# Sums of the inner level formed in the down stage instead of being stored: one kernel of an attention-like layer and a gated network, on 8 cores

### What is the reference?

```python
xn = layernorm(x)                       # x: 4 x 4096 x 2048
# first branch: a product, a scan over positions, a product
xp = einsum('btd,ed->bte', xn, W_in)
dt = softplus(einsum('btd,hd->bth', xp, W_dt) + b_dt)
a  = exp(dt[..., None] * -exp(log_A))
ys = associative_scan(combine, (a, xp.reshape(B, T, H, hd)), axis=1)
y1 = einsum('btd,ed->bte', ys.reshape(B, T, D), W_out)
# second branch, int8 weights with a scale for each column
gate = silu((xn @ w_gate) * s_gate)     # 2048 -> 8192
up   = (xn @ w_up) * s_up
y2   = ((gate * up) @ w_down) * s_down  # 8192 -> 2048
return x + y1 + y2
```

### Which lines change?

The gate stage stores only the four plain blocks of F for each outer sum; the four VectorE operations that formed the inner sums there go (`dve_inner`), and the buffers shrink from 7 to 4 blocks. The down stage loads four whole blocks of F for each outer product (28 blocks of 2 MB, in halves) into four buffers, and VectorE forms four F sums in place beside the four weight sums. Sums on both sides now follow one order of the inner products, in which the third product needs one F sum and one weight sum. Weight blocks that need no cast are loaded by SyncE's queue, those that are cast from int8 (`qi` 1 and 4, and the first) by GpSimd's. One outer accumulator takes the place of two, the outer products come in another order, and 96 accumulating output transfers take the place of 64 (32 of them in `qi` 5). The core of the diff:

```diff
-ORD_Q = (0, 1, 5, 6, 3, 4, 2)
-ORD_R = (0, 1, 5, 6, 4, 3, 2)
-OUT_Q = {1: (0, 0), 4: (1, 0), 5: (1, 1), 6: (0, 1)}
-BLK = {1: (0, 0), 4: (1, 1), 5: (1, 0), 6: (0, 1)}
+ORD_Q = (0, 1, 5, 4, 2, 6, 3)
+BLK = ((0, 0), (1, 0), (1, 1), (0, 1))
+BLK_K = (1, 4, 5, 6)
+F_OF = (0, 1, 2, 3, 2, 0, 1)
+W_OF = (0, 1, 2, 1, 0, 2, 3)
+OUT_Q = {1: ((0, 0, 1),), 2: ((1, 0, 1),), 4: ((0, 1, 1),), 5: ((1, 0, 0), (1, 1, 1)), 6: ((1, 0, 0),)}
...
+def f_slots(qi):
     b = [0, 1, 2, 3]
     for _ in range(qi):
-        b = [b[2], b[0], b[1], b[3]]
+        b = [b[3], b[2], b[0], b[1]]
...
-    FB = [at(f"FB{i}", 155648 + 14336 * i, [P, 2, 7, QW], F16) for i in range(2)]
-    SO = [at(f"SO{i}", 184320 + 7168 * i, [P, 7, QW], F16) for i in range(2)]
+    FB = [at(f"FB{i}", 155648 + 8192 * i, [P, 2, 4, QW], F16) for i in range(2)]
+    SO = [at(f"SO{i}", 188416 + 4096 * i, [P, 4, QW], F16) for i in range(2)]
...
-    F_b = [at(f"F{i}", 172032 + 8192 * i, [P, 8, QW], F16) for i in range(3)]
-    F_b.append(at("F3", 81920, [P, 8, QW], F16))
+    Fs = [at("Fs0", 172032, [P, 16, QW], F16), at("Fs1", 0, [P, 16, QW], F16),
+          at("Fs2", 16384, [P, 16, QW], F16), at("Fs3", 81920, [P, 16, QW], F16)]
...
-    acc_a = at("acc_a", 0, [P, 2, 2, 4, QW], F32)
-    acc_b = at("acc_b", 32768, [P, 2, 2, 4, QW], F32)
-    vA = at("vA", 65536, [P, 4, QW], F32)
-    vB = at("vB", 73728, [P, 4, QW], F32)
-    sdb = at("sdb", 90112, [P, DM], F32)
+    acc = [at("acc0", 65536, [P, 2, 4, QW], F32), at("acc1", 32768, [P, 2, 4, QW], F32)]
...
-                base = set_b if k in (1, 3, 5) else set_a
-                W = Wb[b[(0, 1, 0, 2, 0, 1, 3)[k]]]
-                if k == 0:
-                    TE.wait_ge(s_wl[b[0]], 64 * (qi + 1))
-                elif k == 1:
-                    TE.wait_ge(s_wl[b[1]], 64 * (qi + 1))
+                base = set_b if k in (1, 2, 3) else set_a
+                F, W = Fs[f[F_OF[k]]], Wb[w[W_OF[k]]]
+                fresh = k in (0, 1, 2)
+                if k in (0, 1, 3):
+                    TE.wait_ge(s_F[f[k]], 32 * (qi + 1))
+                if k < 2:
+                    w_landed(TE, qi, w[k])
                 elif k == 2:
-                    TE.wait_ge(s_wv, 4 * qi + 2)
+                    TE.wait_ge(s_fv, 4 * qi + 1)
+                    TE.wait_ge(s_wv, 4 * qi + 1)
+                elif k == 3:
+                    TE.wait_ge(s_wv, 4 * qi + 3)
                 elif k == 4:
+                    TE.wait_ge(s_fv, 4 * qi + 2)
+                elif k == 5:
+                    TE.wait_ge(s_fv, 4 * qi + 3)
                     TE.wait_ge(s_wv, 4 * qi + 4)
-                fresh = k in (0, 1, 3)
-                TE.wait_ge(s_F[2 * p % 4], 16 * (2 * p // 4 + 1))
+                else:
+                    TE.wait_ge(s_fv, 4 * qi + 4)
...
-    def dve_inner(i):
-        fb = FB[i % 2]
-        VE.wait_ge(s_f, 4 * i + 4)
-        vchain(VE.tensor_add(out=fb[:, :, 4, :], in0=fb[:, :, 6, :], in1=fb[:, :, 3, :]))
-        VE.tensor_sub(out=fb[:, :, 6, :], in0=fb[:, :, 0, :], in1=fb[:, :, 6, :])
-        vchain(VE.tensor_sub(out=fb[:, :, 5, :], in0=fb[:, :, 4, :], in1=fb[:, :, 0, :]))
-        VE.tensor_sub(out=fb[:, :, 2, :], in0=fb[:, :, 1, :], in1=fb[:, :, 5, :]).then_inc(s_fin, 1)
-
...
+    def w_landed(eng, qi, slot):
+        cast = [x for x in range(qi + 1) if (ORD_Q[x] < 3) == (ORD_Q[qi] < 3)]
+        eng.wait_ge((s_wc if ORD_Q[qi] < 3 else s_wl)[slot], 32 * len(cast))
+    def dve_S3_T3(qi):
+        w, f = w_slots(qi), f_slots(qi)
+        VE.wait_ge(s_F[f[0]], 32 * (qi + 1))
+        VE.wait_ge(s_F[f[2]], 32 * (qi + 1))
+        VE.tensor_sub(out=Fs[f[2]][:, :, :], in0=Fs[f[0]][:, :, :],
+                      in1=Fs[f[2]][:, :, :]).then_inc(s_fv, 1)
+        w_landed(VE, qi, w[2])
+        w_landed(VE, qi, w[3])
+        VE.tensor_sub(out=Wb[w[2]][:, :, :], in0=Wb[w[3]][:, :, :],
+                      in1=Wb[w[2]][:, :, :]).then_inc(s_wv, 1)
+    def dve_T2(qi):
+        w = w_slots(qi)
+        VE.wait_ge(s_d, 28 * qi + 4)
+        VE.wait_ge(s_wv, 4 * qi + 1)
+        VE.tensor_add(out=Wb[w[0]][:, :, :], in0=Wb[w[2]][:, :, :],
+                      in1=Wb[w[0]][:, :, :]).then_inc(s_wv, 1)
+    def dve_T4(qi):
+        w = w_slots(qi)
+        VE.wait_ge(s_d, 28 * qi + 8)
+        VE.wait_ge(s_wv, 4 * qi + 2)
+        VE.tensor_sub(out=Wb[w[1]][:, :, :], in0=Wb[w[1]][:, :, :],
+                      in1=Wb[w[0]][:, :, :]).then_inc(s_wv, 1)
+    def dve_S2_S1_T1_S4(qi):
+        w, f = w_slots(qi), f_slots(qi)
+        VE.wait_ge(s_d, 28 * qi + 12)
+        VE.wait_ge(s_F[f[3]], 32 * (qi + 1))
+        VE.wait_ge(s_fv, 4 * qi + 1)
+        VE.tensor_sub(out=Fs[f[2]][:, :, :], in0=Fs[f[3]][:, :, :],
+                      in1=Fs[f[2]][:, :, :]).then_inc(s_fv, 1)
+        VE.wait_ge(s_fv, 4 * qi + 2)
+        VE.tensor_add(out=Fs[f[0]][:, :, :], in0=Fs[f[0]][:, :, :],
+                      in1=Fs[f[2]][:, :, :]).then_inc(s_fv, 1)
+        VE.tensor_sub(out=Wb[w[2]][:, :, :], in0=Wb[w[3]][:, :, :],
+                      in1=Wb[w[0]][:, :, :]).then_inc(s_wv, 1)
+        VE.tensor_sub(out=Fs[f[1]][:, :, :], in0=Fs[f[1]][:, :, :],
+                      in1=Fs[f[2]][:, :, :]).then_inc(s_fv, 1)
+    def dve_buf(n):
+        if n < 4:
+            VE.wait_ge(s_ot[n], 16 * 16)
+        elif n >= NOT:
+            VE.wait_ge(s_oy[n % NOT], 16 * (n // NOT))
+        return ot[n % NOT][:, :]
+    def dve_store(n, src):
+        col = out_tile(n)[1]
+        VE.tensor_mul(out=ot[n % NOT][:, :], in0=src, in1=sdb[:, col:col + QW]).then_inc(s_o, 1)
...
             elif qi == 5:
-                VE.tensor_add(out=aa, in0=aa, in1=src)
-                vchain(VE.tensor_add(out=buf, in0=ab, in1=src))
-                VE.engine_nop().then_inc(s_rd, 1)
-            elif qi:
-                vchain(VE.tensor_add(out=buf, in0=ab if qi == 4 else aa, in1=src))
-                VE.engine_nop().then_inc(s_rd, 1)
-            if qi in OUT_Q:
-                dve_out(o)
+                buf = dve_buf(n)
+                dve_store(n, src)
...
+        elif qi == 5:
+            buf = dve_buf(n)
+            dve_store(n, v)
+            buf = dve_buf(n + 1)
+            VE.tensor_add(out=buf, in0=a, in1=v).then_inc(s_us, 1)
+            VE.wait_ge(s_us, 12 * qi + 4 * j + t + 1)
+            dve_store(n + 1, buf)
...
     def dve_down():
+        VE.wait_ge(s_sd, 16)
+        vchain(VE.tensor_scalar(out=sdb[:, :], in0=sdb[:, :], scalar1=isc[:, 0:1],
+                                scalar2=None, op0=ALU.mult))
         for qi in range(7):
-            for k in range(7):
-                if k in (0, 1, 2, 3):
-                    dve_wops(qi, k)
-                if qi == 0 and k == 0:
-                    VE.wait_ge(s_sd, 16)
-                    vchain(VE.tensor_scalar(out=sdb[:, :], in0=sdb[:, :], scalar1=isc[:, 0:1],
-                                            scalar2=None, op0=ALU.mult))
-                if k in (1, 4, 5, 6) and not (qi == 0 and k == 6):
-                    for t in range(4):
-                        dve_tile(qi, k, t)
-                elif qi == 0 and k == 6:
-                    VE.wait_ge(s_q0c, 4)
-                    VE.engine_nop().then_inc(s_rd, 4)
+            dve_S3_T3(qi)
+            dve_T2(qi)
+            for t in range(4):
+                dve_tile(qi, 0, t)
+            dve_T4(qi)
+            dve_S2_S1_T1_S4(qi)
+            for j in (1, 2, 3):
+                for t in range(4 if j < 3 or qi else 0):
+                    dve_tile(qi, j, t)
...
+    def w_free(eng, qi, role):
+        eng.wait_ge(s_d, 28 * qi + 16 + 4 * role)
+        if role == 1:
+            eng.wait_ge(s_wv, 4 * qi + 4)
...
     def pool_down():
         for i in range(4):
             GP.wait_ge(s_ot[i], 16 * 16)
         for qi in range(7):
-            if qi in OUT_Q:
-                for t in range(4):
-                    pool_y(qi, 1, t)
-            if qi < 6:
-                for role in range(2):
-                    for c in range(4):
+            if qi < 6 and ORD_Q[qi + 1] < 3:
+                for role in range(4):
+                    for c in range(2):
                         pool_W(qi + 1, role, c)
-                pool_W(qi + 1, 2, 0)
-                pool_W(qi + 1, 2, 1)
-            if qi in OUT_Q:
-                for t in range(4):
-                    pool_y(qi, 4, t)
-            if qi < 6:
-                pool_W(qi + 1, 2, 2)
-                pool_W(qi + 1, 2, 3)
-                for c in range(4):
-                    pool_W(qi + 1, 3, c)
-            if qi in OUT_Q:
-                for k in (5, 6):
-                    for t in range(4):
-                        pool_y(qi, k, t)
+            for n, o in enumerate(OUTS):
+                if o[0] == qi:
+                    pool_y(n)
         for i in range(NOT):
-            GP.wait_ge(s_oy[i], 16 * len(range(i, 64, NOT)))
+            GP.wait_ge(s_oy[i], 16 * len(range(i, len(OUTS), NOT)))
...
+    def sp_F(qi, role, c):
+        slot = f_slots(qi)[role]
```

(229 more changed lines are left out.)

47 lines of the change are left out of this document (10 added, 37 removed).

### Where does the old version spend its time?

One profiled execution on the slowest core, in us unless ns is written; L12 is line 12 of the kernel. 1 busy time (PEld: TensorE's weight loads), 2 busy tenths in 40 slices (PEclk: granted clock), 3 DMA queues, 4 the chain that ended last, 5 costly groups with the idle time before them and its releaser, 6 DMA issues.

```text
span 2858.0 us, 35603 instructions; the slowest of 8 cores (2829.9 to 2858.0 us)
## 1 busy us (share of the span) xinstructions
PE 2758.8 (97%) x12955; PEld 1257.6 (44%) x12976; DVE 1479.7 (52%) x1703; ACT 696.0 (24%) x810; POOL 209.4 (7%) x357
## 2 busy tenths in 40 slices
PE   5999999999999999999999999999999969999788
PEld 3544444444444444444444444444444434444333
DVE  3332457666666666566656665742231433443453
ACT  3352233333333333333333333210001100100000
POOL 1000000000000000000000000000001020012021
PEclk8999999999999999999999999999999989999899
DMA  9742147679887876676667667779967896688896
GB/s 199 197 151 84 60 116 207 165 177 215 192 198 164 214 179 166 157 194 180 166 159 195 165 164 178 184 237 285 314 202 243 231 245 216 214 257 260 208 272 135
DMA packets 259851, 553.51 MB, mean 194 GB/s; under 512 B 17984, under 2 KB 163680, under 8 KB 235488
## 3 DMA queue, kind: packets, MB, share of 16 engines
q1 hardware_dynamic: 174384, 302.03, 36.2%
q0 software_dynamic: 50832, 167.93, 24.6%
q10 hardware_dynamic: 34464, 81.28, 12.4%
HBM read 324.51 MB, written 205.82 MB: 186 GB/s over the span
## 4 chain that ended last, share of the span: by engine, by line
PE 90%; DMA 6%; DVE 2%; issue 1%; ACT 1%; POOL 0%; ACTq 0%; DVEq 0%; SPq 0%; POOLq 0%
PE ps L372 51%; PE ps L449 11%; PE ps L456 10%; PE ps L308 9%; PE ps L403 8%; DMA Wb<-t_scr 3%; DMA a_s<-dt_scr 2%; PE ps L294 1%; DMA Wb<-wd 1%; PE ps L283 1%; DVE Wb L919 0%; DVE Wb L914 0%; DMA wr<-wgu 0%; DMA xb<-x_full 0%; DVE stat L677 0%
## 5 line engine op out<-in xcount | busy, mean ns | idle before, releaser
L372 PE MATMUL ps<-X,wop 128*128 128x512 f16 x2048 | 453.3, 379 | 4.3 <-ACT sD L569 4.3
L372 PE MATMUL ps<-X,wr 128*128 128x512 f16 x2048 | 452.7, 379 | 0.0
L372 PE MATMUL ps<-T,wop 128*128 128x512 f16 x2048 | 452.5, 379 | 0.0
L449 PE MATMUL ps<-Wb,F 128*128 128x512 f16 x1568 | 353.6, 384 | 46.7 <-DVE Wb L919 46.7
L456 PE MATMUL ps<-Wb,F 128*128 128x512 f16 x1568 | 346.4, 379 | 0.0
L372 PEld LDWEIGHTS ps<-X,wop 128*128 128x128 f16 x2048 | 200.1, 98 | 247.1 <-issue 6.6
L372 PEld LDWEIGHTS ps<-X,wr 128*128 128x128 f16 x2048 | 200.2, 98 | 241.8 <-issue 0.7
L372 PEld LDWEIGHTS ps<-T,wop 128*128 128x128 f16 x2048 | 200.3, 98 | 241.7 <-issue 0.2
L449 PEld LDWEIGHTS ps<-Wb,F 128*128 128x128 f16 x1568 | 154.9, 99 | 237.9 <-issue 57.9
L308 PE MATMUL ps<-X,win 128*128 128x512 f16 x1024 | 234.4, 383 | 1.3 <-ACT X L485 1.3
L456 PEld LDWEIGHTS ps<-Wb,F 128*128 128x128 f16 x1568 | 153.5, 98 | 184.9
(11 more groups left out here) (108 smaller groups left out, 2249.2 us busy)
## 6 DMA issues: line engine op xcount, KB each, us to landing
F<-f_scr SPq DMA_DIRECT2D x98, 1024.0 KB, 7.7
wr<-wgu POOLq DMA_DIRECT2D x64, 1024.0 KB, 11.2
f_scr<-FB SPq DMA_DIRECT2D x64, 896.0 KB, 9.3
f_scr<-SO SPq DMA_DIRECT2D x48, 896.0 KB, 7.2
t_scr<-wt SPq DMA_DIRECT2D x64, 512.0 KB, 8.2
Wb<-t_scr POOLq DMA_DIRECT2D x64, 512.0 KB, 9.3
Wb<-wd POOLq DMA_DIRECT2D x48, 512.0 KB, 8.3
xb<-x_full SPq DMA_DIRECT2D x18, 1024.0 KB, 7.9
```

The costliest lines, as they stand in the source:

```text
L372: inst = TE.matmul(bank(2 * pb + h), lhs[:, kt, :], rhs[:, kt, h * 512:(h + 1) * 512], start=bool(first) and kt == 0, stop=(kt == 7), skip ...
L449: inst = TE.matmul(bank(base + t), F_b[2 * p % 4][:, kt, t * P:(t + 1) * P], W[:, kt, :], start=fresh and kt == 0, stop=False, skip_group_ ...
```

### How long did it take before?

| | before |
|---|---|
| median of 3 runs | 2862.83 us (2857.72 to 3012.11) |
| the profiled execution's own time | 2859.63 us |
| its span on the slowest core (core 2) | 2858.0 us |
| spans of the 8 cores | 2829.9 to 2858.0 us, granted clock 0.987 to 0.991 |
| PE busy | 2758.8 us (97% of the span) |
| DVE busy | 1479.7 us (52%) |
| ACT busy | 696.0 us (24%) |
| DMA | 553.51 MB, mean 194 GB/s |
| down stage, first matmul to the end of the span | 2114.1 to 2858.0 us |
| F loads (`F<-f_scr`) | 98 of 1024 KB, 7.7 us to landing |
| accumulating output transfers (`y_out<-ot`) | 64 of 256 KB, 16.2 us to landing |

### What did the forecast say?

It took TensorE to bound the kernel: 2862.8 - 46.7 (pauses) - 7.7 (slow matmuls) = 2808.4 us; with a remaining pause of 5 to 10 us allowed, it predicted 2814 us, range 2803 to 2845.

### What happened to the run time?

Slower: a run takes 0.65% more time than it did.

The changed kernel is slower by a little: it took 2876.92, 2879.52 and 2880.18 us, a ratio of 1.0065 to the kernel before, 95% interval 1.0036 to 1.0094. Its span was 2874.9 us; its counterpart is core 5 of the kernel before, with 2855.1 us.

The account below looks back on a forecast made before the run.

Parts of the forecast that it names:

- The sum if every pause went: Down stage: without TensorE's three stops (46.7 us) and the slow matmuls after them (7.7 us), 2862.8 us becomes 2808.4 us.
- the lighter gate stage buys nothing: Gate stage: TensorE waits for almost nothing there, so removing VectorE work and stores gains nothing by itself.
- The change takes away the reason twice over: Down stage: late weight loads (up to 38.4 us) cease, with F loads 98 to 56 and uncast weights off the outputs' queue.
- the second half of the step: Down stage: uncast weights no longer share a queue with output transfers, which was to help weight loads; no separate size.
- One weight sum fewer, about 4.4 us: Down stage, third product of an outer product: it waits for one weight sum fewer, about 4.4 us.
- The cost of outputs: Down stage, fifth index: 32 outputs at 0.57% of 708 us per MB, at least 34 us in 97 us.
- The remaining pause: Down stage: a pause of 5 to 10 us stays before the last outer product, so about 2814 us.
- The way in which the prediction said it could be slower: Down stage: late buffers or held VectorE pause all six changes, 22.3 + 2.6 us each, 2958 us; over 2% slower 0.05.

### Why was the prediction wrong?

**Main cause.** TensorE stands still at the change from one outer product to the next, until the last weight block for the third product has landed and been summed; after the sixth outer product, the one with the most outputs, it also waits for output buffers. These pauses were to go. They grew from 43.6 to 65.3 us on the core compared (core 5), because the 16 DMA engines are full just there, with 16 MB of blocks that come free late and with accumulating output transfers that cost 7.4 us of all 16 engines for each MB. With every output transfer cut to one row and nothing else touched, no core waits at all in the down stage and the kernel takes 2802.3 us; with the outputs whole but written without accumulating it takes 2821.8 us, against 2879.5 for the changed kernel. The growth of the pauses and 8.5 us more of slow matmuls behind them, less the 6.0 us by which the down stage began earlier and 4.4 us saved behind the last matmul, are the 19.8 us by which that core ended later.

**The sum if every pause went: right to 6 us.** It was put at 2808.4 us, from 46.7 us of standing and 7.7 us of slow matmuls behind it. Without pauses the kernel took 2802.3. On core 5 of that run the down stage began 5.5 us earlier than before (2109.2 for 2114.7 us), and 5.0 us of waits for ScalarE in the gate stage were gone: that the lighter gate stage buys nothing was wrong by about this much.

**"The change takes away the reason twice over": the step that failed.** It read fewer F transfers (56 for 98) as free time for the last weight load, and weights that no longer share a queue with the outputs as a second relief. In the middle of an outer product the engines' share did fall, from 77% to 30%. In the 76 us around the end of the second one they stayed full, 73 us of all 16 engines before and 75 now, and the last weight block took 34.5 us instead of 37.4. Loads fell there, from 64 to 52 us of the engines' time, but outputs rose from 9 to 22 us. Two things did this. Whole blocks held in four buffers come free only with the last four products, so the next loads gather there. And before, eight output transfers had to stand behind the last weight loads in the one queue; with a queue to themselves, all but one of the sixteen of an outer product went ahead of it. So, by these traces, the second half of the step worked against the weight load: both queues drew on the same 16 engines. The Trainium skill, in "DMA: Bandwidth & Descriptors", section "Issuing engines are not separate DMA queues", says that transfers run on the same 16 DMA engines whichever engine starts them; the trace agrees, with 69.2% and 26.7% of the engines' time going to the two queues at once. No run put the outputs back behind the weights, so what that order alone costs is not shown.

**"One weight sum fewer, about 4.4 us": wrong.** The second of the two weight sums (T2) did leave the operands of the third product. But this product now writes the banks of the second, and has to wait for the tiles that clear them, which stand behind T2 in VectorE's order. With T2 moved behind the tiles the kernel gained about 9 us in place of the 18 that four such sums would give, because the fourth product then waited for the sum after it and the pause ahead of the last outer product stayed.

**The cost of outputs: mis-sized.** It was taken from a queue that also carried plain weight loads, 0.57% of 708 us or 4.0 us for each MB, "at least 34 us" for the 32 transfers of qi 5 (the sixth outer product). Outputs by themselves cost 7.4, so 62 us for 8.4 MB. Beside 54 us of loads that is more than the 97 us of an outer product. Written without accumulating, they cost 2.6 us for each MB.

**The remaining pause: forecast in one place, found in four.** The forecast allowed 5 to 10 us ahead of the last outer product only. Each change that follows an outer product with outputs has one: on the core compared 17.1, 14.5 and 11.5 us after qi 1, 2 and 4, and 13.8 + 8.4 us after qi 5. The one after qi 2 is new, since the new order gives that product outputs. With only the 32 added output transfers cut to one row, that pause went and the kernel took 2851.8 us, 0.3% faster than before; with them it is 0.65% slower. They alone turn the sign. The way in which the prediction said it could be slower (all six changes pausing 22 us, 2958 us) had the mechanism in it, but gave it all six changes; the two after outer products without outputs (qi 0 and 3) do not pause. At these two the next weights also come from int8 and through GpSimd's queue; but the change after qi 2, where they come through SyncE's, lost its pause with the added outputs alone, so the outputs decide.

What stays open: whether the same loads would fit if they were spread over the whole outer product, or if the outputs were held back until the last weight block has landed. Neither was tried; the stretches above only argue for it.

### What carries over to other kernels?

Bytes saved shorten a wait only if the stretch where it ends becomes emptier: before counting on it, look at the DMA share of that stretch, at what sets the moment at which each load can start, and at what else will move into the room. Ask also what a shared queue held back before it is split. Price a transfer by a stretch in which its kind runs alone, and an accumulating one not by its bytes. When a change reorders operands, also follow the destination banks and the in-order queue of the engine that clears them.

### What did the runs show of the hardware that was not expected?

- Accumulating output transfers of 256 KB took 7.4 us of the 16 engines' time for each MB, the same writes without accumulation 2.6 us, and plain writes of such blocks in the stage before 2.7 us. The Trainium skill, in "DMA: Bandwidth & Descriptors", section "Rules for kernel authors", says that an accumulate reads its destination and writes it later; that fits a higher price, but no run here shows the reads by themselves.
- With accumulating outputs, one core of each pair (0 and 1, 2 and 3, 4 and 5, 6 and 7) ended 21 to 27 us after the other in the changed kernel, and not always the same one: 2849.5 and 2874.6, 2851.1 and 2875.2, 2850.3 and 2874.6, 2850.4 and 2871.4 us in one execution. The kernel before has it too (2833.9 and 2855.1 us on cores 4 and 5 of its profile). With the same outputs written without accumulating, the cores of a pair ended at most 8.5 us apart, and with the outputs cut to one row all eight within 3.2 us (2797.4 to 2800.6). The Trainium skill, in "HBM Reference", section "Specifications (TRN2)", says that the two cores of a pair share the bandwidth of their memory. That the slow cores come one to a pair fits this, but no run here shows the memory's part; whether the time of an accumulating transfer goes in the engines or there, and why one core of a pair loses, was not tested.
- The loads took longer for each MB when outputs ran beside them, 3.4 us against 84.7% of 41.4 us for 11.86 MB, 3.0 us, without.
